# A decoder layer on one core: the context load moved ahead of later inputs, the first products split from the bias preparation, and the routing chain spread over three batches

## What was changed

The context is issued after inputs 1 and 2 instead of after all 15, when the low parts are ready, and the three small columns go ahead of it. The query and key weights and the filter get semaphores of their own; their high and low parts are made first, and the other weights after the first transform's copy. The bias division is cut into three goes (query and key, value, the rest), the last behind the first turn. The matmul that adds the first bias stands behind both halves. In the expert block the routing chain is cut into more pieces, laid between the shared work of batches 0 to 2, and the counting matmul comes one step later.

```diff
 # sync queue
-                with sp.Fori(1, B) as i:
+                def load_inputs(i):
                     sp.wait_ge(x_loaded, i * 16)
                     sp.dma_start(resid[:, i], ...).then_inc(x_loaded, 16)
-                sp.wait_ge(prep, 2 + 8)
+                for i in (1, 2):
+                    load_inputs(i)
+                for name, tile in later_cols.items(): sp.dma_start(tile[:, :], ...).then_inc(ctx_loaded, 16)
+                sp.wait_ge(prep, 2)
                 sp.wait_ge(w_lo, HALVES)
                 for k in range(KB):
                     sp.dma_start(ctx_all[:, k], ...).then_inc(ctx_loaded, 16)
-                for name, tile in later_cols.items(): ...
+                with sp.Fori(3, B) as i:
+                    load_inputs(i)
 # GpSimd
-                pool.wait_ge(w_hi, len(hi) + 1)
                 for name in lo:
+                    pool.wait_ge(w_hi, 1 if name == "wqk" else len(hi) + 1)
 # ScalarE: high parts of rows, cols, wv, minus0, evens
-                (ahead of hi["wqk"], behind wait_ge(loaded, 16 * NLOAD))
+                (other_weights(), behind fxt_hi of the first turn)
 # VectorE
-                dve.wait_ge(loaded, 16 * NLOAD)
-                dve.wait_ge(rows_loaded, 16 * NROWS)
+                dve.wait_ge(wqk_loaded, 32)
+                dve.wait_ge(filt_loaded, 32)
                 for k in range(KB):
                     nc.vector.tensor_tensor(raw["wqk"][:, k, :], raw["wqk"][:, k, :], filt, ALU.mult).then_inc(scaled, 1)
+                dve.wait_ge(rows_loaded, 16 * NROWS)
...
-                divide_biases(slice(0, NBIAS * E))
+                def first_biases():                   # called behind fxt_lo of the first turn
+                    nc.vector.tensor_copy(dc3[0:3, :], dc3f[:, :]).then_inc(prep, 1)
+                    dve.wait_ge(prep, steps)
+                    divide_biases(slice(0, 2 * E))
+                    divide_biases(slice(2 * E, 3 * E))
+                    if not back:                      # behind pm_lo, pn_lo of the first turn
+                        divide_biases(slice(3 * E, NBIAS * E))
 # TensorE
-                            pe.wait_ge(loaded, 16 * NLOAD)
-                            pe.wait_ge(prep, 2 + 8)
-                            pe.wait_ge(w_lo, HALVES)
+                            pe.wait_ge(w_hi, 1)
+                                if f == 0 and n == 1 and not back:
+                                    pe.wait_ge(w_lo, 1)
-                            if f == 0:
-                                nc.tensor.matmul(bank[1][:, :], dc3[:, :], bias_parts[:, 0:2 * E], ...)
-                        last.then_inc(qk_done, 1)
+                        if not back:
+                            pe.wait_ge(prep, 2 + 8)
+                        nc.tensor.matmul(bank[1][:, :], dc3[:, :], bias_parts[:, 0:2 * E], ...).then_inc(qk_done, 1)
+                        (v_half(0): waits w_lo HALVES, then prep 2 + 16; the first output product: prep 2 + 24)
 # experts, TensorE
+        shared.down(pe, 0, 0, True)
+        shared.gate_up(pe, 2, 0, 0, False)
         pe.wait_ge(step, COUNTS_READY)
         (counting matmuls)
-        shared.down(pe, 0, 0, True)
-        with pe.Fori(1, B // 2) as pair:
+        shared.gate_up(pe, 2, 0, 1, False)
+        shared.down(pe, 1, 1, False)
+        shared.pe_turn(pe, 3, 1)
+        with pe.Fori(2, B // 2) as pair:
 # experts, VectorE: order of the shared pieces between the chain's links
-        gated(0,0) | hidden_low(0,0) | gated(0,1) | hidden_low(0,1) x_low(2) gated(1,0) | hidden_low(1,0)
-        | slots_of(0) | gated(1,1) | slots_of(1) | hidden_low(1,1) add(0), then turns 2, 3, ...
+        gated(0,0) | hidden_low(0,0) gated(0,1) | hidden_low(0,1) x_low(2) | gated(1,0) | hidden_low(1,0) | gated(1,1)
+        | hidden_low(1,1) add(0) x_low(3) | gated(2,0) | hidden_low(2,0) | gated(2,1) | slots_of(0)
+        | hidden_low(2,1) add(1) | slots_of(1), then turns 3, 4, ...
```

More of the change, by code:

```diff
@@ L222, in attention @@
         loaded = sem("weights_loaded")
+        wqk_loaded, filt_loaded = sem("wqk_loaded"), sem("filter_loaded")
         rows_loaded = sem("rows_loaded")
@@ L251, in attention @@
         zero_rows = zeros[:, :].rearrange("p (j c) -> p j c", c=ROW)
-        NLOAD = 11
-        NROWS = 2 + NBIAS + 4
+        NLOAD = 9
+        NROWS = NBIAS + 4
         OUTPUT = (6, 0)
@@ L271, in _ @@
                 sp.dma_start(fwd[:, :, :], kxm(a["forward"])).then_inc(fwd_loaded, 16)
-                sp.dma_start(raw["wqk"][:, :, 0:E], kxm(a["wq_t"])).then_inc(loaded, 16)
-                sp.dma_start(raw["wqk"][:, :, E:2 * E], kxm(a["wk_t"])).then_inc(loaded, 16)
+                sp.dma_start(raw["wqk"][:, :, 0:E], kxm(a["wq_t"])).then_inc(wqk_loaded, 16)
+                sp.dma_start(raw["wqk"][:, :, E:2 * E], kxm(a["wk_t"])).then_inc(wqk_loaded, 16)
                 sp.dma_start(raw["wv"], kxm(a["wv_t"])).then_inc(loaded, 16)
@@ L281, in _ @@
                 sp.dma_start(inv[:, :, :], kxm(a["inverse"])).then_inc(loaded, 16)
-                with sp.Fori(1, B) as i:
+                def load_inputs(i):
                     sp.wait_ge(x_loaded, i * 16)
                     sp.dma_start(resid[:, i], a["x"].rearrange("b (k p) e -> p b k e", p=P)[:, i]).then_inc(x_loaded, 16)
-                sp.wait_ge(prep, 2 + 8)
+                for i in (1, 2):
+                    load_inputs(i)
+                for name, tile in later_cols.items():
+                    sp.dma_start(tile[:, :], a[name].rearrange("(k p) -> p k", p=P), allow_slow_non_contiguous=True).then_inc(ctx_loaded, 16)
+                sp.wait_ge(prep, 2)
                 sp.wait_ge(w_lo, HALVES)
@@ L289, in _ @@
                     sp.dma_start(ctx_all[:, k], a["ctx_t"].rearrange("b p k s -> k p b s")[k]).then_inc(ctx_loaded, 16)
-                for name, tile in later_cols.items():
-                    sp.dma_start(tile[:, :], a[name].rearrange("(k p) -> p k", p=P), allow_slow_non_contiguous=True).then_inc(ctx_loaded, 16)
+                with sp.Fori(3, B) as i:
+                    load_inputs(i)
                 for name, tile in later_w.items():
@@ L375, in _ @@
                 for h in range(2):
-                    act.dma_start(filt[:, h * E:(h + 1) * E], bcast(a["freq_filter"], P)).then_inc(rows_loaded, 16)
+                    act.dma_start(filt[:, h * E:(h + 1) * E], bcast(a["freq_filter"], P)).then_inc(filt_loaded, 16)
                 for n, v in enumerate(("bq", "bk", "bv", "bo", "bxo")):
@@ L382, in _, with other_weights @@
                 act.dma_start(beta[:, :], bcast(a["ln_beta"], P)).then_inc(rows_loaded, 16)
[L383 to L389, removed]
                 act.wait_ge(scaled, KB)
                 nc.scalar.activation(hi["wqk"][:, :, :], raw["wqk"], ACT.Copy).then_inc(w_hi, 1)
+                def other_weights():
+                    act.wait_ge(loaded, 16 * NLOAD)
+                    act.wait_ge(padded, PADDED)
+                    for name in ("wv", "minus0", "evens"):
+                        nc.scalar.activation(hi[name][tuple([slice(None)] * len(shape[name]))], raw[name], ACT.Copy).then_inc(w_hi, 1)
+                    for row in (0, LOW_ROW):
+                        nc.scalar.activation(hi["rows"][row:row + 1, :], raw["rows"][row:row + 1, :], ACT.Copy).then_inc(w_hi, 1)
+                    nc.scalar.activation(hi["cols"][:, :], raw["cols"][:, 0:1].broadcast_to([P, COPIES]), ACT.Copy).then_inc(w_hi, 1)
                 def body(i, front, back, ahead):
@@ L399, in body @@
                         nc.scalar.activation(fxt_hi[:, :, :].rearrange("p k f -> p (k f)"), bank[0][:, :], ACT.Copy).then_inc(fx_copied, 1)
+                        if not back:
+                            other_weights()
                     if back:
@@ L466, in _ @@
                 dve.wait_ge(padded, PADDED)
-                dve.wait_ge(loaded, 16 * NLOAD)
-                dve.wait_ge(rows_loaded, 16 * NROWS)
+                dve.wait_ge(wqk_loaded, 32)
+                dve.wait_ge(filt_loaded, 32)
                 for k in range(KB):
                     nc.vector.tensor_tensor(raw["wqk"][:, k, :], raw["wqk"][:, k, :], filt, ALU.mult).then_inc(scaled, 1)
+                dve.wait_ge(rows_loaded, 16 * NROWS)
                 nc.vector.tensor_tensor(bias3[:, 0:2 * E], bias3[:, 0:2 * E], filt[0:3, :], ALU.mult).then_inc(prep, 1)
-                nc.vector.tensor_copy(dc3[0:3, :], dc3f[:, :]).then_inc(prep, 1)
                 steps = 2
@@ L481, in step @@
                     dve.wait_ge(prep, steps)
-                dve.wait_ge(prep, steps)
                 def divide_biases(cut):
@@ L533, in body @@
                         nc.vector.tensor_tensor(fxt_lo[:, :, :].rearrange("p k f -> p (k f)"), bank[0][:, :], fxt_hi[:, :, :].rearrange("p k f -> p (k f)"), ALU.subtract).then_inc(fx_lo_ready, 1)
+                    if not back:
+                        first_biases()
                     if ahead:
@@ L629, in body @@
```

(41 more changed lines are left out.)

## The computation

```python
x = x + attn(layernorm(x))        # q, k, v = x@w.T + b; rfft over time; |q_f * conj(k_f) * filter^2|;
                                  # irfft, softmax over time, product with v_f, irfft, @wo.T + bo, layernorm
x = x + xattn(layernorm(x), ctx)  # r = decay*r + ctx_t*ctx_t per step; gate, tanh state; out projection
h = layernorm(x)
scores = softmax(h @ gate_w.T); topk_w, topk_idx = top_k(scores, 2)
pos = cumsum(one_hot(topk_idx)) - 1; keep = pos < capacity
y = sum_e comb[:, e] * (silu(h@we_gate[e].T) * (h@we_up[e].T)) @ we_down[e].T
sh = silu(h@ws_gate.T) * (h@ws_up.T) @ ws_down.T
x = x + y + sh
```

## The kernel as it stood

| | us |
|---|---|
| median of 3 runs (945.22 to 949.70) | 949.62 |
| the profiled execution | 949.92 |
| its span | 948.0 |
| TensorE busy, share of the span | 885.1, 93% |
| VectorE busy | 632.0, 67% |
| ScalarE busy | 424.2, 45% |
| GpSimd busy | 337.9, 36% |
| TensorE busy of the first 30 us | 3.95 |
| TensorE busy from 52 to 90 us | 27.55 |
| TensorE busy from 600 to 620 us | 16.61 |

### One profiled run, no edit

One profiled execution on the slowest core, in us unless ns is written; L12 is line 12 of the kernel. 1 busy time (PEld: TensorE's weight loads), 2 busy tenths in 40 slices (PEclk: granted clock), 3 DMA queues, 4 the chain that ended last, 5 costly groups with the idle time before them and its releaser, 6 DMA issues. The chain is left out here.

```text
span 948.0 us, 25350 instructions
## 1 busy us (share of the span) xinstructions
PE 885.1 (93%) x9203; PEld 788.2 (83%) x9203; DVE 632.0 (67%) x1886; ACT 424.2 (45%) x1011; POOL 337.9 (36%) x352
## 2 busy tenths in 40 slices
PE   1678999999989999999999999989999999999994
PEld 1556777777778888888888887889999999999994
DVE  5537878788744777777777665876666566666662
ACT  2354665666433334444443432333333355555552
POOL 4104344433430001000100100067783156666675
PEclk8898999999999999999999999999999999999997
DMA  5389300000120000100010000233432567777654
GB/s 153 89 263 415 160 22 22 22 22 11 34 78 2 25 25 25 37 32 22 22 44 12 14 25 13 89 105 128 144 110 52 121 126 138 130 139 140 98 82 49
DMA packets 77967, 76.87 MB, mean 81 GB/s; under 512 B 20539, under 2 KB 74063, under 8 KB 76623
## 3 DMA queue, kind: packets, MB, share of 16 engines
q1 hardware_dynamic: 62692, 58.14, 20.9%
q0 software_dynamic: 14592, 17.33, 10.1%
q10 hardware_dynamic: 618, 0.54, 0.4%
HBM read 34.94 MB, written 38.93 MB: 78 GB/s over the span
## 5 line engine op out<-in xcount | busy, mean ns | idle before, releaser
L1601 POOL DMA_INDIRECT out<-tok,slot_beside x80 | 125.7, 1571 | 97.3 <-ACT tok L1702 52.8
L1090 PEld LDWEIGHTS bank<-blend_hi,a_part 128*128 128x128 f16 x3072 | 102.2, 96 | 36.9 <-DVE blend_hi L879 28.7
L981 ACT ACTIVATE state<-bank 128x32 f32<-128x32 f32 x256 | 50.5, 197 | 166.4 <-PE bank L1090 164.1
L1090 PE MATMUL bank<-blend_hi,a_part 128*128 128x16 f16 x3072 | 116.3, 170 | 0.5 <-DVE blend_hi L879 0.4
L879 DVE TENSOR_TENSOR blend_hi<-gate,state 128x32 f16<-128x32 f32 x256 | 49.2, 192 | 73.2 <-ACT state L981 71.5
L796 POOL TENSOR_SCALAR ve_in<-mv_in 128x2 f32<-128x2 f32 x16 | 3.5, 217 | 223.3 <-DVE mv_in L838 223.3
L1448 POOL DMA_INDIRECT dispatched<-tok,slot_rank x64 | 66.4, 1038 | 43.1 <-DVE slot_rank L1477 23.9
L1090 PE MATMUL bank<-blend_lo,a_part 128*128 128x16 f16 x1024 | 63.9, 171 | 0.0
L882 DVE TENSOR_TENSOR blend_lo<-blend,blend_hi 128x32 f16<-128x32 f32 x256 | 49.1, 192 | 8.9
L338 POOL TENSOR_TENSOR ctx_sq<-tok 128x512 f32 (+1 forms) x16 | 16.6, 1039 | 104.2 <-DVE sums_all L527 78.9
L603 PE MATMUL bank<-fwd,xn 128*128 128x256 f32 x128 | 33.5, 409 | 21.5 <-DVE xn L456 21.5
(11 more groups left out here) (295 smaller groups left out, 2815.0 us busy)
## 6 DMA issues: line engine op xcount, KB each, us to landing
dispatched<-zeros SPq DMA_DIRECT2D x10, 1088.0 KB, 16.8
tok<-dispatched SPq DMA_DIRECT2D x40, 256.0 KB
resid<-in_x SPq DMA_DIRECT2D x16, 256.0 KB, 2.8
tok<-in_ctx_t SPq DMA_DIRECT2D x2, 2048.0 KB, 11.6
x_after_attention<-resid SPq DMA_DIRECT2D x16, 256.0 KB, 2.1
resid<-x_after_attention SPq DMA_DIRECT2D x16, 256.0 KB, 2.8
tok<-xf SPq DMA_DIRECT2D x16, 256.0 KB, 2.5
out<-resid SPq DMA_DIRECT2D x64, 64.0 KB
```

Of the source, the lines that this page charges most:

```text
L981: nc.scalar.activation(state[q][:, :, t, :], acc[q][:, :, t, :], ACT.Tanh, scale=1.0 / (A_UP * UP)).then_inc(tanh_done, 1)
L1090: last = nc.tensor.matmul(acc[q][:, m, t, :], a_part[i][:, k, m * P:(m + 1) * P], operand[:, k, :], start=False, stop=False, skip_group_ch ...
L1601: nc.gpsimd.indirect_dma_start(out=rows_out, out_offset=bass.IndirectOffsetOnAxis(beside[:, j, k, 1:2].bitcast(U32), 0), in_=yo[j % ECH][: ...
```

## On the chip

New time over old: 0.9773, so faster.

The changed kernel takes 925.73 us (median of 4 runs, 925.43 to 926.17) against 947.86 us for the kernel before (4 runs, 945.22 to 949.70): a ratio of 0.9773, 95% interval 0.9757 to 0.9789, so about 22 us less. The forecast was 927 us. In the profiled executions the span falls from 948.0 to 923.7 us, and TensorE's share of it rises from 93% to 96%. One run with the context's move alone (944.69 us) and one with both attention changes (937.59 us) lie apart from their neighbours; they are counted, so those two intervals are wide and the two ratios differ a little from the quotient of the medians.

The account below looks back on a forecast made before the run. The path was taken as start-up, attention on TensorE, the recurrence, shared batches on TensorE and routed experts, with three TensorE waits changed. 11.7 + 8 + 3, about 22.7 us off 949.6, gave 927 us, range 921 to 935.

Parts of the forecast that it names:

- the context no longer comes last: Attention, TensorE's 10.16 us wait and the slow transform behind it: issuing the context at about 22 us removes about 11.7 us.
- The first products: Attention's start: products near 14 us instead of 29.48, VectorE at the second normalisation 11 us sooner; net 8 us.
- what was given back: Attention's second turn: about 3 us return when the last bias share, some 5 us, delays that turn's low part.
- The routing: Expert block: spreading the routing pieces brings the second half of batch 2 to about 618 us; net 3 us.
- The rival with a late scatter: Expert block: the later scatter on GpSimd overruns its 25 us slack, giving about 956 us; chance of slower 0.03.

## Looking back

### Why the prediction was right, and where a step was wrong

**The main cause: the context no longer comes last.** Before, one queue loaded fifteen inputs, then the context, at 53.47 us, and then three small columns, and TensorE stood idle for 10.16 us ahead of the fourth input's transform, which then ran at a low clock. The prediction put this at 11.7 us. With the queue's order changed alone the kernel took 936.3 us against 948.5, and the stretch that holds the wait became 11.92 us shorter in the trace. Mechanism and size were right, with one thing overlooked: GpSimd's wait did not end with the context but with the last of the columns, the decay. The context's two halves, issued at 53.5 and 53.9 us, took 9.2 and 14.1 us to land, so it was there by 68.0 us; the decay's load was issued at 63.43 us and landed just before GpSimd went on at 69.67. So up to about 2 us of the wait were due to the columns' place in the queue. The run with the new order moved context and columns together; neither was moved by itself.

**The first products: right in kind, mis-sized, and conditional.** The prediction expected 11 us from products that no longer wait for all weights and biases, less 3 us returned. The trace gives 8.51 us and 2.08 returned, 6.43 net instead of 8. The gross was too high because VectorE reached the second normalisation at 28.34 us, not near 26. The bias parts were ready at 21.34 and 24.57 us, not near 20 and 23: the first share took 6.30 us (15.04 to 21.34) beside GpSimd's low parts, and a share of the same size took 4.79 us (29.67 to 34.46) when GpSimd was still. The same subtraction in the two shares shows it, 1.67 us and 0.68. The normalisation then also waited 1.28 us for a GpSimd copy that started at 27.60 us.

The prediction listed this gain as a term of its own. It has no value of its own: with the early products alone, and the context still loaded last, the kernel took 948.7 us against 948.5, because the wait for the context grew from 10.16 to 16.68 us. With the early products and the early context, but the old routing, it took 930.8 us, 5.6 below the early context alone. The sum came out since the context's move was in it.

**The step that failed: what was given back.** The prediction let the last bias share delay the second turn by about 3 us. With that share left out altogether the stretch from the second input's transform to the third's became only 0.35 us shorter, and the second transform was still slow (3.72 us). What came back is mainly the clock: after idle gaps of 2.13 and 2.83 us TensorE's second transform ran at a granted clock of 0.50 of full speed and took 3.76 us, where the next took 1.89, a loss of 1.87 us. With the gaps filled by dummy matmuls that transform took 1.89 us. Busy DMA engines are not the reason: DMA's busy share was 1.10 beside this slow transform, but with the early products alone it was 0.33 and the transform was slow all the same (3.46 us, granted clock 0.51). The Trainium skill, "TensorE: Matmul & The Clock Gate", section "What's actually happening", says that the throttled state is the default and activity releases it; the trace agrees, with 0.50 after the gaps and 1.00 when they were filled.

**The routing: right in kind, and in size as far as the runs can tell.** The prediction gave 3 us to a chain spread so that TensorE's halves of batches wait less. With the new spread alone the kernel took 944.45 us against 948.50, 4.05 us less (2.7 to 5.4 by the interval of the ratio). In the two profiles TensorE's idle time in the stretch falls from 3.56 to 1.53 us, and the products behind the longest wait (2.4 us) shrink from 4.62 to 3.14 us at the full clock. VectorE's work there is the same, 39.3 and 38.7 us: it was only put where TensorE had work in the meantime. The clock's share varies between executions: with the old routing those products took 4.62 and 4.42 us in two profiles, but 3.13 and 3.14 in two others. So how much of the gain is the shorter wait and how much the clock stays open.

**The rival with a late scatter did not come about.** It needed GpSimd's scatter, about 10 us later, to overrun its slack. Counted from the block's first load the scatter starts 7.5 us later (31.85 us against 24.39), and the divided weights are still ready 15.4 us ahead of their use.

The total landed close, 925.7 us for 927, partly by luck. The 1.6 us too much for the first products stand against about 1 us too little for the routing. And the forecast was counted from 949.6 us, where the four runs of the kernel before have a median of 947.9; the gain itself is 22.1 us for 22.7.

### What to carry to other kernels

Two waits in a row on one path do not add up: shortening the earlier one is worth nothing while a transfer further on sets the time, so ask first which wait ends last, and measure the parts together as well as alone. A load that many turns will read belongs ahead of loads that only later turns need. A gap on TensorE can cost its length and then slower matmuls behind it, here 1.87 us in one transform, so price both.

### What the runs showed of the hardware that was not expected

The granted clock of two short stretches of the changed kernel, 24.63 to 26.30 us, behind an idle gap of 2.13 us, and 29.14 to 32.35, behind one of 2.83 (length, busy time of PE, PEld, DVE, ACT and POOL with counts, granted clock, DMA share, GB/s):

```profile
24.63:26.30 1.67, 1.67 (x7) 1.38 (x7) 1.50 (x5) 0.00 (x0) 0.34 (x1) 0.50 1.09 363
29.14:32.35 3.21, 3.21 (x8) 2.58 (x9) 3.07 (x7) 0.00 (x0) 0.00 (x0) 0.50 1.10 347
```

Both stand at 0.50, the 1.2 GHz level; in the kernel whose gaps were filled with dummy matmuls the second transform (33.25 to 35.14 us) stands at 1.00, the 2.4 GHz level. Ahead of the first of the two stretches TensorE had been idle for 1.94 us, had worked from 21.40 to 22.50 us still at 1.00, and had been idle for 2.13 us. No gap since its first work at 9.73 us had been longer.

VectorE was slower while GpSimd read the on-chip memory too. The same subtraction over 3 partitions and 512 columns took 1.67 us (16.65 us in the timeline after) beside GpSimd's subtraction and 0.68 us without it:

```profile
16.24 1.53 POOL L365 TENSOR_TENSOR wv_lo<-tok,wv_hi 128x512 fp32r<-128x512 f32 x1 [1.31 <-ACT cols_hi L398]
...
31.27 0.68 DVE L496 TENSOR_TENSOR sums_all<-sums_all 3x512 f32<-3x512 f32 x1
```

The Trainium skill, "SBUF — State Buffer", section "Who interferes with whom", says that a VectorE instruction with two inputs in that memory contends with a GpSimd instruction that reads it; the trace agrees, with these two durations.

A column load of 1 KB behind the context held the sync queue for 6.69 us in the kernel before, and one ahead of the context 0.47 us in the kernel after (14.62 us). The decay's load, for which GpSimd waited, came behind it:

```profile
55.94 6.69 SPq L291 DMA_DIRECT2D col_bi<-in_bi  x1
...
63.43 0.71 SPq L291 DMA_DIRECT2D col_decay<-in_decay  x1
```
